# Expert slots of a vision block: blocks of 128 replaced by pairs of 64

**Profiler page.** The page is one execution under the profiler, slowest core; times in us unless marked ns, Lnnn a source line. Parts: engine busy times, 40 slices in busy tenths (PEclk is TensorE's granted clock), DMA queues, the critical chain, the costliest instruction groups (busy, mean ns, idle before and its releaser), DMA issues.

```text
span 215.0 us, 4716 instructions
## 1 busy us (share of the span) xinstructions
PE 192.9 (90%) x1558; PEld 164.5 (77%) x1558; DVE 108.3 (50%) x433; ACT 81.3 (38%) x275; POOL 91.4 (42%) x113
## 2 busy tenths in 40 slices
PE   7998798799987988878759799999999999999993
PEld 5896585456765856657544489999999999999982
DVE  5006275845445486565757046777777823100143
ACT  2007435698575774675120332322222222322100
POOL 8973000375583765876374003222223322435200
PEclk9999699999999999999958999999999999999999
DMA  6980015599999930101124885678778777651232
GB/s 174 394 191 22 0 34 143 79 225 221 192 166 336 422 124 18 40 0 40 37 68 96 226 231 160 149 163 172 154 175 189 169 161 152 152 130 18 26 98 85
DMA packets 18441, 30.28 MB, mean 141 GB/s; under 512 B 1703, under 2 KB 14969, under 8 KB 17906
## 3 DMA queue, kind: packets, MB, share of 16 engines
q1 hardware_dynamic: 15650, 27.57, 48.9%
q0 software_dynamic: 2768, 2.41, 8.0%
HBM read 22.03 MB, written 7.93 MB: 139 GB/s over the span
## 4 chain that ended last, share of the span: by engine, by line
PE 68%; DVE 10%; issue 7%; ACT 6%; POOL 4%; DMA 2%; SPq 1%; DVEq 0%; ACTq 0%; POOLq 0%
PE ps L1302 15%; PE ps L1289 11%; PE ps L1290 11%; PE ps L1187 4%; PE ps L1042 3%; ACT Eb L655 3%; PE ps L1122 3%; PE ps L1170 3%; POOL Eb L544 2%; PE ps L1032 2%; DVE mx L807 2%; PE ps L1094 2%; PE ps L1141 2%; PE ps L1095 2%; PE ps L1278 2%
## 5 line engine op out<-in xcount | busy, mean ns | idle before, releaser
L597 POOL DMA_INDIRECT sums<-mid,slot_row x15 | 23.6, 1572 | 59.5 <-DVE mid L978 46.4
L1289 PE MATMUL ps<-XT,early 128*128 128x128 f32 x204 | 39.6, 276 | 0.6 <-ACT XT L733 0.6
L1290 PE MATMUL ps<-XT,early 128*128 128x128 f32 x204 | 39.4, 275 | 0.0
L739 ACT ACTIVATE mid<-ps 128x384 f32<-128x384 f32 x34 | 16.7, 491 | 57.7 <-PE ps L1290 57.7
L1302 PE MATMUL ps<-early,mid 128*128 x204 | 36.0, 326 | 0.0
L544 POOL TENSOR_TENSOR Eb<-Eb,rs 128x400 f32<-128x400 f32 (+2 forms) x23 | 20.2, 879 | 37.0 <-DVE rs L834 36.8
L1302 PEld LDWEIGHTS ps<-early,mid 128*128 128x128 f32 x204 | 32.8, 190 | 0.0
L1289 PEld LDWEIGHTS ps<-XT,early 128*128 128x128 f32 x204 | 31.0, 192 | 1.0 <-issue 1.0
L1290 PEld LDWEIGHTS ps<-XT,early 128*128 128x128 f32 x204 | 31.0, 192 | 0.0
L978 DVE TENSOR_SCALAR mid<-ps,mid 128x192 f32<-128x192 f32 x17 | 7.1, 418 | 31.6 <-PE ps L1302 28.7
L655 ACT ACTIVATE Eb<-ps,mx 128x100 f32<-128x100 f32 (+1 forms) x60 | 19.8, 344 | 5.9 <-DVE mx L807 3.0
(11 more groups left out here) (192 smaller groups left out, 349.0 us busy)
## 6 DMA issues: line engine op xcount, KB each, us to landing
early<-in_w SPq DMA_DIRECT2D x17, 576.0 KB
early<-in_w SPq DMA_DIRECT2D x4, 1152.0 KB, 17.0
slots_in<-zero SPq DMA_DIRECT2D x1, 3977.0 KB, 24.4
pT<-in_patches SPq DMA_DIRECT2D x6, 392.0 KB, 6.9
mid<-slots_in SPq DMA_DIRECT2D x17, 97.0 KB, 3.5
vrep<-values SPq DMA_DIRECT2D x2, 384.0 KB
wsb<-in_weights SPq DMA_DIRECT2D x1, 720.0 KB
wsb<-in_weights SPq DMA_DIRECT2D x1, 438.8 KB
```

The lines of the kernel that those rows point to most:

```text
L597: pool.indirect_dma_start(out=sums, out_offset=bass.IndirectOffsetOnAxis(ap=slot_row[:, b:b + 1], axis=0), in_=ysb[:, b % 3, :], in_offset ...
L739: act.activation(hT[:, b % 2, 3 * n:3 * n + 3, :], ps[:, 2 * (b % 2) + n, 0:3 * P].rearrange("p (f m) -> p f m", f=3), ACT.Gelu_apprx_tanh ...
L1289: pe.matmul(o, W1[:, w, 0, P * f:P * f + P], XT[:, b % 2, 0, :], start=True, stop=False)
L1290: ins = pe.matmul(o, W1[:, w, 1, P * f:P * f + P], XT[:, b % 2, 1, :], start=False, stop=True)
```

**Timings so far.**

| | us |
|---|---|
| median of 3 runs | 215.44 (215.43 to 216.97) |
| the profiled execution | 216.84 |
| its span | 215.0 |
| TensorE busy in the span | 192.9 (90%) |
| VectorE, ScalarE, GpSimd busy | 108.3, 81.3, 91.4 |
| mean granted TensorE clock | 0.974 |

**Computes.**

```python
h = concatenate([cls, patches @ W + b + pos_emb], axis=1)
h = h + attn(layernorm(h))
x = layernorm(h)
probs = softmax(x @ gate_w + gate_b)
topv, topi = top_k(probs, 2)
topv = topv / sum(topv)
comb = sum(topv[..., None] * one_hot(topi, 8), axis=2)
g = gelu(einsum('bnd,edf->bnef', x, w1) + b1)       # w1: 8 x 192 x 768
y = einsum('bnef,efd->bned', g, w2) + b2            # w2: 8 x 768 x 192
ffn = einsum('bne,bned->bnd', comb, y)
h = h + ffn + bk_scale * (clip(feats(x)) @ out_w + out_b)
```

**Patch.**

- Slots are padded to 64 rows for each expert instead of 128: 26 half blocks, taken two at a time as 13 pairs. The two halves of a pair have each its own W1 and its own W2.
- The first product of a pair is cut into pieces of 64 weight columns by 64 tokens; neighbouring pieces write to the two halves of the PSUM partitions (`c`). The second product runs the two halves of the slots (`one`, `two`) into the two halves of the partitions; the second half's W2 is first copied by ScalarE to a fixed tile (`copy_w2`).
- W1 is loaded as 96 rows of 6 KB, without a row for the bias and without cleared rows below it. All eight biases lie in 8 more rows, loaded once into each buffer, and a one-hot of the expert, written beside the token by ScalarE, picks one of them.
- The sums in HBM are kept twice, one copy for each half of a pair (so that two slots of one token never meet in one add), and the two copies are added at the end.
- The next block's transposes follow the first product instead of preceding it, with one PSUM bank instead of two; the spectral products stand ahead of the second-to-last second product; the outputs are written by two queues; some tiles share memory with others that are done.

The core of the diff:

```diff
+    HP = P // 2
+    NHB = (2 * N - E) // HP + E
+    NB = -(-NHB // 2)
+    assert NHB % 2 == 0
+    ID, SHARE = D + E, D + E + 1
+    DS = D + E + 2
...
-        W1 = early[:, 0:NW * 2 * F].rearrange("p (w a f) -> p w a f", w=NW, a=2)
-        W2 = early[:, NW * 2 * F:].rearrange("p (e m n) -> p e m n", e=E, m=FM)
-        XT = sb("XT", [P, 2, 2, P])
+        W1 = early[:, 0:NW * 4 * F].rearrange("p (w k a f) -> p w k a f", w=NW, k=2, a=2)
+        W2 = early[:, NW * 4 * F:].rearrange("p (e m n) -> p e m n", e=E, m=FM)
+        W2B = vrep[:, :, :].rearrange("p b n -> p (b n)")[:, 0:2 * FM * D].rearrange("p (k m n) -> p k m n", k=2, m=FM)
...
+        sums_of = nc.dram_tensor("sums", [2 * 6 * P, D], F32).ap()
+        sums = [sums_of[6 * P * k:6 * P * (k + 1), :] for k in range(2)]
...
-            sp.dma_start(sums[1 + N:, :], zero[:, 0:D]).then_inc(s_dr, 16)
+            sp.dma_start(sums[0][1 + N:1 + N + P, :], zero[:, 0:D]).then_inc(s_dr, 16)
+            sp.dma_start(sums[1].rearrange("(p b) n -> p b n", p=P), zero[:, None, 0:D].broadcast_to([P, 6, D])).then_inc(s_dr, 16)
+            for w in range(NW):
+                for k in range(2):
+                    sp.dma_start(W1[H:H + E, w, k, 1, :], b1).then_inc(s_bias, 16)
...
-                e = nc.sync.value_load(ebi[0:1, b:b + 1], min_val=0, max_val=E - 1)
+                es = [nc.sync.value_load(ebi[0:1, 2 * b + k:2 * b + k + 1], min_val=0, max_val=E - 1) for k in range(2)]
                 if b >= NW:
-                    sp.wait_ge(s_h1, 2 * (b - NW + 1))
-                sp.dma_start(W1[0:H, w, :, :], w1[bass.DynSlice(e, 1)].rearrange("e p (a f) -> p (e a) f", a=2)).then_inc(s_w1[w], 16)
-                sp.dma_start(W1[H:H + 1, w, 1, :], b1[bass.DynSlice(e, 1)]).then_inc(s_w1[w], 16)
-
-            def token_row(b):
-                return nc.sync.value_load(row_i[0:1, b:b + 1], min_val=0, max_val=T * E)
-
-            def load_tokens(b, r=None):
-
-                if r is None:
-                    r = token_row(b)
+                    sp.wait_ge(s_h1, 4 * (b - NW + 1))
+                for k in range(2):
+                    sp.dma_start(W1[0:H, w, k, :, :], w1[bass.DynSlice(es[k], 1)].rearrange("e p (a f) -> p (e a) f", a=2)).then_inc(s_w1[w], 16)
+
+            def token_rows(b):
+                return [nc.sync.value_load(row_i[0:1, 2 * b + k:2 * b + k + 1], min_val=0, max_val=2 * T * E) for k in range(2)]
+
+            def load_tokens(b, rows_=None):
+
+                if rows_ is None:
+                    rows_ = token_rows(b)
                 if b >= 4:
-                    sp.wait_ge(s_xg[b % 4], 16 * (b // 4))
-                sp.dma_start(xg[:, b, :], xs_dram[bass.DynSlice(r, 1)].rearrange("b p n -> p (b n)")).then_inc(s_xg[b % 4], 16)
-
+                    sp.wait_ge(s_xg[b % 4], 32 * (b // 4))
+                for k in range(2):
+                    sp.dma_start(xg[HP * k:HP * k + HP, b, :], xs_halves[bass.DynSlice(rows_[k], 1)].rearrange("b p n -> p (b n)")).then_inc(s_xg[b % 4], 16)
...
-            sp.wait_ge(s_w1z, 1)
             load_w1(0)
             sp.wait_ge(s_brow, 1)
-            first_rows = [token_row(b) for b in range(2)]
+            first_rows = token_rows(0)
             sp.wait_ge(s_sct, 16 * 2 * T)
-            for b in range(2):
-                load_tokens(b, first_rows[b])
+            load_tokens(0, first_rows)
+            load_tokens(1)
             load_w1(1)
...
+            for k, into in enumerate((acc, acc2)):
+                sp.dma_start(into[:, :, :], sums[k][1:1 + P * T, :].rearrange("(t p) n -> p t n", p=P)).then_inc(s_sld, 16)
             rows = out.rearrange("b s d -> (b s) d")
-            for t in range(T):
+            for t in range(0, T, 2):
...
+                m = ROWS[t]
+                act.wait_ge(s_oh, t + 1)
+                act.activation(xk[0:m, :, t, D:ID], oh[0:m, :, t, :], ACT.Copy).then_inc(s_ohp, 1)
...
+            def copy_w2(b):
+
+                e = nc.scalar.value_load(ebi[0:1, 2 * b + 1:2 * b + 2], min_val=0, max_val=E - 1)
+                if b >= 2:
+                    act.wait_ge(s_y, 2 * (b - 1))
+                act.activation(W2B[:, b % 2, :, :], W2[:, bass.DynSlice(e, 1), :, :].rearrange("p e m n -> p (e m) n"), ACT.Copy).then_inc(s_w2b, 1)
+
+            def copy_rows(b):
+
+                act.wait_ge(s_bt, b + 1)
+                if b >= 2:
+                    act.wait_ge(s_h1, 4 * b - 4)
+                act.activation(XT[0:H + E, b % 2, :, :], ps[0:H + E, 6, 0:2 * P].rearrange("p (a m) -> p a m", a=2), ACT.Copy).then_inc(s_btc, 1)
+
+            def gelu(b, n):
+
+                if n == 0 and b >= 2:
+
+                    act.wait_ge(s_y, 2 * (b - 1))
+                act.wait_ge(s_h1, 4 * b + 2 * n + 2)
+                act.activation(hT[:, b % 2, 3 * n:3 * n + 3, :], ps[:, 2 * (b % 2) + n, 0:3 * P].rearrange("p (f m) -> p f m", f=3),
+                               ACT.Gelu_apprx_tanh).then_inc(s_ge, 1)
+
+            copy_rows(0)
             for b in range(NB):
-
-                act.wait_ge(s_bt, b + 1)
-                act.wait_ge(s_set, filled("XT"))
-                act.activation(XT[0:H, b % 2, :, :], ps[0:H, 6 + b % 2, 0:256].rearrange("p (a m) -> p a m", a=2), ACT.Copy).then_inc(s_btc, 1)
-                for n in range(2):
-                    if n == 0 and b >= 2:
-
-                        act.wait_ge(s_y, b - 1)
-                    act.wait_ge(s_h1, 2 * b + n + 1)
-                    act.activation(hT[:, b % 2, 3 * n:3 * n + 3, :], ps[:, 2 * (b % 2) + n, 0:3 * P].rearrange("p (f m) -> p f m", f=3),
-                                   ACT.Gelu_apprx_tanh).then_inc(s_ge, 1)
+                gelu(b, 0)
+                if b + 1 < NB:
+                    copy_rows(b + 1)
+                gelu(b, 1)
+                copy_w2(b)
...
+                if b == LAST[1]:
+                    dve.wait_ge(s_sld, 32)
+                    dve.tensor_tensor(acc[:, :, :], acc[:, :, :], acc2[:, :, :], ALU.add).then_inc(s_all, 1)
+                copy_block(b)
...
-                    o = ps[:, 2 * (b % 2) + f // 3, P * (f % 3):P * (f % 3) + P]
-                    pe.matmul(o, W1[:, w, 0, P * f:P * f + P], XT[:, b % 2, 0, :], start=True, stop=False)
-                    ins = pe.matmul(o, W1[:, w, 1, P * f:P * f + P], XT[:, b % 2, 1, :], start=False, stop=True)
-                    if f % 3 == 2:
-                        ins.then_inc(s_h1, 1)
-
-            def outputs(b):
-                e = nc.tensor.value_load(ebi[0:1, b:b + 1], min_val=0, max_val=E - 1)
+                    for k in range(2):
+                        for m, rows_ in ((0, H), (1, H + E)):
+                            for c in range(2):
+                                at = P * f + HP * c
+                                ins = pe.matmul(ps[HP * c:HP * c + HP, 2 * (b % 2) + f // 3, P * (f % 3) + HP * k:P * (f % 3) + HP * k + HP],
+                                                W1[0:rows_, w, k, m, at:at + HP], XT[0:rows_, b % 2, m, HP * k:HP * k + HP], start=(m == 0), stop=(m == 1))
+                                if f % 3 == 2 and k == 1 and m == 1:
+                                    ins.then_inc(s_h1, 1)
+
+            def outputs(b, e):
+
                 if b >= 2:
                     pe.wait_ge(s_yc, b - 1)
-                o = ps[:, 4 + b % 2, 0:D]
+                pe.wait_ge(s_w2b, b + 1)
                 for f in range(FM):
                     if f % 3 == 0:
                         pe.wait_ge(s_ge, 2 * b + f // 3 + 1)
-                    ins = pe.matmul(o, hT[:, b % 2, f, :], W2[:, bass.DynSlice(e, 1), f, :].rearrange("p e n -> p (e n)"), start=(f == 0), stop=(f == FM - 1))
-                ins.then_inc(s_y, 1)
+                    one = pe.matmul(ps[0:HP, 4 + b % 2, 0:D], hT[:, b % 2, f, 0:HP], W2[:, bass.DynSlice(e, 1), f, :].rearrange("p e n -> p (e n)"),
+                                    start=(f == 0), stop=(f == FM - 1))
+                    two = pe.matmul(ps[HP:P, 4 + b % 2, 0:D], hT[:, b % 2, f, HP:P], W2B[:, b % 2, f, :], start=(f == 0), stop=(f == FM - 1))
+                one.then_inc(s_y, 1)
+                two.then_inc(s_y, 1)
...
+                hidden(b)
                 if b + 1 < NB:
                     spread(b + 1)
-                hidden(b)
                 if b == 0:
                     turn_shares()
                 if b == 1:
 
                     pe.wait_ge(s_ctc, 1)
+                if b == NB - 1:
+                    spectral(0, T - 1)
                 if b >= 1:
-                    outputs(b - 1)
-            spectral()
-            for k in range(len(LAST) - 1):
+                    outputs(b - 1, e)
+                e = output_expert(b)
+            spectral(T - 1, T)
+            outputs(NB - 1, e)
+            for k in range(len(LAST)):
                 picked(k)
-            outputs(NB - 1)
-            picked(len(LAST) - 1)
```

(140 more changed lines are left out.)

30 lines of the change are left out of this document (13 added, 17 removed).

**Outcome.** The kernel now needs 2.8% more time.

| | before | changed |
|---|---|---|
| median | 216.07 us (215.43 to 216.97, 4 runs) | 223.96 us (221.37 to 225.82, 4 runs) |
| ratio | | 1.028 (95% interval 1.021 to 1.035) |
| span of the profiled execution | 215.0 us | 222.9 us |
| TensorE busy | 192.9 us (90%) | 187.1 us (84%) |
| matmul records on TensorE | 1,558 | 2,498 |

A forecast was written before the change was run, and what follows sets the result against it. The prediction took TensorE to bound the kernel from 122 us to 205 us. Its terms summed as 215.4 - 19.4 + 4 + 1.5, about 201.5 us, range 195.5 to 209.5.

The forecast's parts named there:

- A pair needs about 5.3 us of DMA: Expert pairs: one W1 with tokens costs about 1.9 us, the second some 1.5; total slightly over TensorE's 4.85 us.
- +4 us over the thirteen pairs: Expert stage: DMA time coming back, partly absorbed because loading starts 6 us before the first product; +4 us in all.
- the tail: End of the kernel: predicted to change by under 1 us.
- Four blocks fall away: -19.4 us: Expert stage: 13 pairs replace 17 blocks, a pair costing TensorE no more than an old block; -19.4 us.
- The halves run side by side: First product of a pair: column halves overlap and small pieces issue fast enough, 96 pieces in 2.7 us.
- +1.5 at the start: Start of the expert stage: first token load, behind twice the W1 and longer routing on VectorE, costs +1.5 us.
- The counter-case: Expert pairs: W1, tokens and adds share DMA badly, 6.5 us a pair, end at 219 us; slower by over 1%: 0.08.

**Why the prediction was wrong.**

**The main cause.** Two W1 a pair, 1,152 KB for some 5.3 us of TensorE's work, fill the 16 DMA engines, and all else that needs them comes late. With one W1 a pair and everything else in place, the changed kernel takes 204.8 us instead of 224.0; with each W1 loaded twice, the kernel before takes 253.7 us instead of 217.4 (it has 17 blocks to load for, where the changed one has 13 pairs).

**"A pair needs about 5.3 us of DMA": the mis-sized term.** The prediction priced the second W1 at 1.5 us, by taking the DMA share of a late window (0.39, 1.9 us in 4.85) off that of the middle (0.78). The late window was no base: it holds no W1, and the adds, which began 3.8 us apart there (193.2 and 197.0 us), took 37.8% of it. In the middle the adds took 20.4% of 40 us, which is 1.0 us for each of some eight blocks, and W1 with tokens 55.1%, 2.7 us a block. By bytes that is 256 GB/s of busy time, so another 576 KB costs 2.3 us, and a pair needs 2.7 + 2.3 + 1.0 = 6.0 us. In the changed kernel W1 and tokens took 36.4 us for 9.17 MB, 5.1 us a pair, and an add 0.7 us, 5.8 us together; its pairs came 6.15 us apart on average ((200.24 - 132.59) / 11). The trace of before would have given this, by a share for each queue. Put into the prediction's sum, 6.0 for 5.3 us is 9 us more over thirteen pairs, so the size of this term explains less than half of the 22.5 us that were missing.

**"+4 us over the thirteen pairs": the step that failed.** It took full DMA engines to mean only that W1 arrives a little later, with loads made ahead to absorb it. In the changed kernel's trace TensorE never waits for W1. What came late were the small transfers without a reserve, and in place of +4 us the late instruction blocks cost +9.8 us and the late adds, in the tail, +6.4:

- TensorE's instructions. Seven pairs stopped for 0.8 to 1.9 us at one place of the stream, behind record 93 of the 96 of their first product. Instructions come in blocks of 16 KB (20 packets, 0.33 MB over the changed kernel), one such packet starts 2.0 to 3.2 us before the end of each stop, and a pair uses about one block, where before a block lasted some three blocks of slots. With 16 small matmuls (32 records) put ahead of the expert stage, the stop moved from record 93 to record 61; with half the W1 traffic there was none. The Trainium skill, page "Runtime: NRT & Kernel Launch", section "Instruction fetch mechanics", says that instructions come in blocks of 16 KiB, 256 instructions, and that the cost of crossing a boundary is mostly hidden. The trace agrees with the size (0.33 MB in 20 packets); beside full DMA engines the crossing was not hidden in seven of the thirteen pairs.
- The adds. An add landed in 7.4 us instead of 3.6, and each waits for the one before, so the last started at 206.0 us, after the end of TensorE's last first product (203.1), and the sums were read back at 215.4. The prediction let the tail change by under 1 us. Behind the last first product it grew from 13.3 to 19.8 us; with one W1 a pair it was 13.8 us, so it is the traffic and not the second copy of the sums that lengthened it. The Trainium skill, page "DMA: Bandwidth & Descriptors", section "Queues, rings and completion order", says that a DMA engine takes turns between its queues packet by packet. The trace fits, in that adds and instruction blocks still got through beside W1, but late (7.4 us for an add).

**The account,** between the two profiled executions. Four blocks fewer at the old price: -19.4 us. Late instruction blocks: 11 x (6.15 - 5.26) = +9.8, of which 9.5 in the seven pairs that stopped. The tail: +6.4. A dearer pair: 5.26 instead of 4.85 us undisturbed, 12 times, +4.9. The start: +5.9. The pause behind the first product: +0.4. Sum +8.0; the spans differ by 7.9. The terms do not add freely: without the adds the kernel still took 221.2 us, because TensorE's stops then grew; with most of the stops gone (16 small matmuls ahead) the adds held the end at a span of 216.7 us.

**"Four blocks fall away: -19.4 us": right in kind.** The halves run side by side: 96 pieces in 2.97 us (2.7 was forecast), while full-width pieces on 64 tokens take 5.57 us and put the kernel at 260.5 us. But the undisturbed pair costs 5.26 us, where the prediction had it cost no more than an old block's 4.85 (+4.9 us in the account), so that the most this change could give was 17 x 4.85 - 13 x 5.26 = 14.1 us. The kernel with one W1 a pair gained 12.7 us (217.5 to 204.8).

**"+1.5 at the start": too small.** The prediction put the first token load 1.5 us longer, behind twice the W1 and a longer routing. That load did take 1.5 us more (4.86 for 3.35 us), but the first product began 3.4 us later (125.9 for 122.5 us). Counted from the last product of the routing it came after 13.6 us instead of 10.4, and with one W1 a pair after 10.4 us again (114.3 to 124.7), so it is the second W1 ahead of the tokens that delays the start; the longer routing and the four token loads, which stay in that run, cost nothing that shows. The other 2.4 us of the start are the first product at half the clock: TensorE waited 2.4 us for the tokens, its granted clock was then 0.50, the level of 1.2 GHz, from 127 to 129 us, and the first product took 5.39 us instead of 3.0. With one W1 a pair it waited 0.8 us, the clock stayed at 1.00, the level of 2.4 GHz, and the product took 3.02 us. That the wait brings the clock down is not shown: with 16 small matmuls ahead it waited only 0.7 us, and the product took 5.39 us at 0.50 all the same.

**The counter-case** named a large part of the right mechanism, W1, tokens and adds sharing the engines badly, at 6.5 us a pair and 219 us; a slower kernel was given 0.08. It did not name the instruction blocks.

**What to carry to other kernels.**

When a change trades TensorE work for traffic, price the traffic by the queue's own bytes and busy time in the stage where it is added, not by subtracting another window's share; at a DMA share of 0.78 there is room for a quarter more, not for twice the main load. Then list what shares the engines without a buffer ahead: serial adds into HBM, token loads that start a stage, instruction blocks. Here those came late, while TensorE never waited for the large load itself.

**What the runs showed of the hardware that was not expected.**

- TensorE can run out of instructions. At 31 ns a record of the first product, a 16 KB block lasts about one pair (6 packets in 40 us, while the pairs came 6.15 us apart), and beside full DMA queues it came 0.5 to 2.2 us late (both ends in the run without adds). With the stream shifted by 32 matmul records two pairs stopped instead of seven; why the place of the boundary should matter so much is not shown.
- In float32, a full-width matmul record on 64 moving columns costs 116 ns, no less than one on 128 columns (111 ns); two 64-wide ones side by side cost 62 ns together.
- W1 and tokens moved at 250 to 256 GB/s of the engines' busy time, at a share of 55% as at 91%. Over the other runs it was 235 GB/s (the kernel before with W1 twice, 97%) to 276 GB/s (first product at full width, 49%).
